# A routed two-layer network: another order of transposes and second layer in the first steps, and of ScalarE's products in the first stage

### What is the reference?

```python
x = rotate(x, theta, phi)                       # pairs (x0,x1) by theta, (x2,x3) by phi
h = layernorm(x) * ln_g + ln_b                  # over the 256 features
h = (h - h.mean(1)) * rsqrt(h.var(1) + 1e-8)    # over the 256 tokens of a sequence
h = h * (softplus(gamma) + 1e-8) + beta         # gamma, beta: a small network of the subject
probs = softmax(h_flat @ router_w)              # 4096 tokens, 8 experts
gates, idx = top_k(probs, 2); gates /= gates.sum()
hid = relu(h_flat @ exp_w1[e] + exp_b1[e])      # 256 -> 1024
eout = hid @ exp_w2[e] + exp_b2[e]              # 1024 -> 256
out = x + sum over the two experts of gate * eout
```

### What was edited?

In steps 2 and 3 TensorE runs the first layer, then the first half of the second layer, then the transposes, then the other half. In step 4 it runs first layer, second layer, transposes, and in step 5 second layer, transposes, first layer. VectorE and ScalarE follow with their parts of a step in a matching order. The copies of a tile's bias, gate and destinations (`tile_meta`) move on VectorE from the split of the hidden rows to the rounding of the tile's own rows, a step earlier. GpSimd issues the load of expert 2's weights behind the output scatters of tile 0 and no longer ahead of them.

In the first stage, for pairs 2 to 6, ScalarE computes the last two of the next pair's eight products behind the inverse roots and no longer ahead of them.

```diff
--- before.py
+++ after.py
@@ -326,9 +326,9 @@
             full = [g for g in range(len(GROUPS) - 1) if GROUPS[g][-1] == n - 2]
             return full[0] + 1 if full else 0
 
-        def first_before_next(s):
-
-            return isinstance(s, int) and 2 <= s <= 4
+        def at(s, *steps):
+
+            return isinstance(s, int) and s in steps
 
         def later(s, tile):
 
@@ -483,8 +483,6 @@
                                 out=sent, out_offset=bass.IndirectOffsetOnAxis(ap=slot_u[:, k, i:i + 1], axis=0),
                                 in_=rows[:, i, :], in_offset=None).then_inc(rows_sent[n % RB], 16)
 
-            pool.wait_ge(w_ready, 2)
-            load_expert(2)
 
             for i in range(3):
                 pool.wait_ge(x_out[i], 16 * len(range(i, PAIRS, 3)))
@@ -516,6 +514,9 @@
                             out=out, out_offset=bass.IndirectOffsetOnAxis(ap=dest[:, i, r:r + 1], axis=0),
                             in_=y[:, i % 2, r, :], in_offset=None, compute_op=ALU.add).then_inc(added[p], 16)
 
+                    if isinstance(t, int) and t == 0:
+                        pool.wait_ge(w_ready, 2)
+                        load_expert(2)
                     split = pool.value_load(table[0:1, T_SPLIT, bass.ds(t, 1)], min_val=0, max_val=1)
                     with pool.If(split > 0):
                         e = pool.value_load(table[0:1, T_EXPERT, bass.ds(t, 1)], min_val=0, max_val=E - 1)
@@ -560,9 +561,9 @@
             nc.scalar.activation(cs[:], co_arg[:], ACT.Sin).then_inc(trig, 1)
             act.wait_ge(trig, 2)
 
-            def products(n, j):
-
-                if j == 0:
+            def products(n, j, halves=(0, 1)):
+
+                if j == 0 and 0 in halves:
                     act.wait_ge(x_in[n % 2], 16 * (n // 2 + 1))
                     if n >= 2:
                         act.wait_ge(turned, n - 1)
@@ -572,11 +573,12 @@
                 b = 2 * n + j
                 src, dst, side = (v[:, 2 * j:2 * j + 2, :].rearrange("p i (g a r) -> p (i g) a r", a=2, r=2)
                                   for v in (xin[:, n % 2], xr[:, n % 3], z[:, n % 2]))
-                for a in range(2):
+                for a in halves:
                     last = nc.scalar.mul(dst[:, :, a, :], src[:, :, a, :], cs[:, a, b:b + 1])
                     if n >= 1:
                         last = nc.scalar.mul(side[:, :, a, :], src[:, :, a, :], sn[:, a, b:b + 1])
-                last.then_inc(scaled, 1)
+                if 1 in halves:
+                    last.then_inc(scaled, 1)
 
             def normalise(n):
 
@@ -646,8 +648,10 @@
             for n in range(2, PAIRS):
                 if n + 1 < PAIRS:
                     products(n + 1, 0)
-                    products(n + 1, 1)
+                    products(n + 1, 1, halves=(0,))
                 inverse_roots(n)
+                if n + 1 < PAIRS:
+                    products(n + 1, 1, halves=(1,))
                 normalise(n)
                 apply_norm(n - 1)
                 if routed_at(n):
@@ -691,13 +695,7 @@
                                 if k % 2 == 1:
                                     last.then_inc(hid_read, 1)
 
-                if first_before_next(s):
-                    evict()
-                    round_rows()
-                else:
-                    round_rows()
-                    evict()
-                if exists(s, 2):
+                def scale_out():
                     with if_real(act, s - 2, sure):
                         t, i = s - 2, (u - 2) % UNROLL
                         if later(s, 4):
@@ -716,6 +714,24 @@
                             slot = act.value_load(table[0:1, T_SLOT, bass.ds(t, 1)], min_val=0, max_val=1)
                             act.wait_ge(stage_in, (e + 2) * 32)
                             nc.scalar.copy(wts[:, bass.ds(slot * (2 * WE), WE)], stage[:]).then_inc(w_high, 1)
+
+                if at(s, 2, 3):
+                    evict()
+                    round_rows()
+                    scale_out()
+                elif at(s, 4):
+                    evict()
+                    scale_out()
+                    round_rows()
+                elif at(s, 5):
+                    scale_out()
+                    round_rows()
+                    evict()
+                else:
+                    round_rows()
+                    evict()
+                    if exists(s, 2):
+                        scale_out()
 
             tile_loop(act, step)
 
@@ -1025,14 +1041,14 @@
                             dve.wait_ge(hin_high, s + 1)
                             nc.vector.tensor_tensor(hin_lo[:, i, :], hin_ps[i], hin_hi[:, i, :],
                                                     ALU.subtract).then_inc(hin_low, 1)
+                            if later(s, 1):
+                                e = dve.value_load(table[0:1, T_EXPERT, bass.ds(s, 1)], min_val=0, max_val=E - 1)
+                                tile_meta(s, i, u % UNROLL, e, later(s, UNROLL))
 
                 def split_hid():
                     if exists(s, 1):
                         with if_real(dve, s - 1, sure):
-                            t, i, k = s - 1, (u - 1) % 2, (u - 1) % UNROLL
-                            if later(s, 2):
-                                e = dve.value_load(table[0:1, T_EXPERT, bass.ds(t, 1)], min_val=0, max_val=E - 1)
-                                tile_meta(t, i, k, e, later(s, 1 + UNROLL))
+                            t, i = s - 1, (u - 1) % 2
                             if later(s, 3):
                                 dve.wait_ge(l2_done, (t - 1) * ETB)
                             for h in range(2):
@@ -1043,17 +1059,7 @@
                                 nc.vector.tensor_tensor(hid_lo[:, i, cols], hid[:, cols], hid_hi[:, i, cols],
                                                         ALU.subtract).then_inc(hid_low, 1)
 
-                if first_before_next(s):
-                    split_hid()
-                    low_rows()
-                else:
-                    low_rows()
-                    split_hid()
-                if isinstance(s, int) and s == 1:
-                    dve.wait_ge(w_high, 2)
-                    low_first(slice(2 * WE, 2 * WE + DC * FF), stage[:, 0:DC * FF])
-                    low_first(slice(2 * WE + DC * FF, 3 * WE), stage[:, DC * FF:WE]).then_inc(w_ready, 1)
-                if exists(s, 2):
+                def sum_out():
                     with if_real(dve, s - 2, sure):
                         t, i = s - 2, (u - 2) % 2
                         e = dve.value_load(table[0:1, T_EXPERT, bass.ds(t, 1)], min_val=0, max_val=E - 1)
@@ -1067,6 +1073,29 @@
                             nc.vector.tensor_tensor(y_raw[:, i, r, :], y_ps[r][:, 0, :], y_raw[:, i, r, :],
                                                     ALU.add).then_inc(y_biased, 1)
 
+                if at(s, 1):
+                    low_rows()
+                    split_hid()
+                    dve.wait_ge(w_high, 2)
+                    low_first(slice(2 * WE, 2 * WE + DC * FF), stage[:, 0:DC * FF])
+                    low_first(slice(2 * WE + DC * FF, 3 * WE), stage[:, DC * FF:WE]).then_inc(w_ready, 1)
+                elif at(s, 3):
+                    split_hid()
+                    low_rows()
+                    sum_out()
+                elif at(s, 4):
+                    split_hid()
+                    sum_out()
+                    low_rows()
+                elif at(s, 5):
+                    sum_out()
+                    low_rows()
+                    split_hid()
+                else:
+                    low_rows()
+                    split_hid()
+                    if exists(s, 2):
+                        sum_out()
 
             step(0, 0, True)
             tile_meta(0, 0, 0, 0, False)
@@ -1247,13 +1276,7 @@
                                 with pe.Else():
                                     first_layer(1, w_ready, need)
 
-                if first_before_next(s):
-                    first()
-                    turn_rows()
-                else:
-                    turn_rows()
-                    first()
-                if exists(s, 2):
+                def second(between=None):
                     with if_real(pe, s - 2, sure):
                         t, i = s - 2, (u - 2) % 2
                         slot = pe.value_load(table[0:1, T_SLOT, bass.ds(t, 1)], min_val=0, max_val=1)
@@ -1270,6 +1293,25 @@
                                                         w_sides[:, bass.ds(slot, 1), 0, cols],
                                                         start=False, stop=(k == FC - 1), skip_group_check=True)
                             last.then_inc(l2_done, 1)
+                            if between is not None and r == 0:
+                                between()
+
+                if at(s, 2, 3):
+                    first()
+                    second(between=turn_rows)
+                elif at(s, 4):
+                    first()
```

(11 more changed lines are left out.)

### What does the profiler show before the change?

One profiled execution on the slowest core, in us unless ns is written; L12 is line 12 of the kernel. 1 busy time (PEld: TensorE's weight loads), 2 busy tenths in 40 slices (PEclk: granted clock), 3 DMA queues, 4 the chain that ended last, 5 costly groups with the idle time before them and its releaser, 6 DMA issues.

```text
span 563.2 us, 12338 instructions
## 1 busy us (share of the span) xinstructions
PE 503.6 (89%) x3417; PEld 469.4 (83%) x3418; DVE 346.1 (61%) x884; ACT 269.7 (48%) x573; POOL 296.3 (53%) x276
## 2 busy tenths in 40 slices
PE   0485767898699999999999999999999999999993
PEld 0484756798699999989999999999999999999992
DVE  4978788887445375466645565555736563755651
ACT  4788968234333534535344444545353445344431
POOL 3114678788422676387347732775268525743233
PEclk9999999999899999999999999999999999999997
DMA  4896544356832207406431452237222632042213
GB/s 119 259 349 203 184 163 129 105 184 193 253 54 40 41 22 208 57 19 178 84 47 29 148 115 38 38 101 150 50 38 56 178 66 40 22 59 33 27 19 40
DMA packets 41745, 58.25 MB, mean 103 GB/s; under 512 B 5504, under 2 KB 35328, under 8 KB 41568
## 3 DMA queue, kind: packets, MB, share of 16 engines
q0 software_dynamic: 18208, 35.27, 27.5%
q1 hardware_dynamic: 23168, 22.38, 13.4%
q10 hardware_dynamic: 320, 0.04, 0.0%
HBM read 32.40 MB, written 25.28 MB: 102 GB/s over the span
## 4 chain that ended last, share of the span: by engine, by line
PE 56%; POOL 10%; issue 8%; DVE 5%; ACT 5%; DMA 2%; ACTq 1%; DVEq 1%; SPq 0%; POOLq 0%
PE ps L1230 25%; PE ps L1267 19%; PE ps L1269 10%; POOL sent_rows L482 8%; POOL wts L528 3%; PE ps L1212 2%; DVE hid_hi L1041 2%; ACT hid L688 1%; DVE y_raw L1064 1%; DVE y_raw L1067 1%; DMA sent_rows<-rows,slot_u 1%; DMA got<-sent_rows 1%; ACT wts L718 1%; ACT h_t L597 1%; ACT z L585 1%
## 5 line engine op out<-in xcount | busy, mean ns | idle before, releaser
L1230 PE MATMUL ps<-hin_hi,wts 128*128 128x256 f32 x1184 | 220.4, 284 | 3.2 <-issue 1.7
L1267 PE MATMUL ps<-wts,hid_hi 128*128 x592 | 211.8, 398 | 0.5 <-DVE y_raw L1067 0.5
L515 POOL DMA_INDIRECT out_dram<-y,dest x74 | 117.9, 1593 | 164.4 <-ACT y L707 143.9
L1230 PEld LDWEIGHTS ps<-hin_hi,wts 128*128 128x128 f32 x1184 | 185.6, 190 | 4.3 <-issue 3.7
L1230 PE MATMUL ps<-hin_lo,wts 128*128 128x256 f32 x592 | 166.8, 282 | 0.0
L1269 PE MATMUL ps<-wts,hid_lo 128*128 x592 | 166.4, 281 | 0.0
L688 ACT ACTIVATE hid<-ps,b 128x256 f32<-128x256 f32 x296 | 113.5, 489 | 71.3 <-DVE dest L1018 59.8
L1267 PEld LDWEIGHTS ps<-wts,hid_hi 128*128 128x128 f32 x592 | 112.0, 189 | 26.5 <-issue 0.8
L1230 PEld LDWEIGHTS ps<-hin_lo,wts 128*128 128x128 f32 x592 | 112.6, 190 | 0.0
L707 ACT ACTIVATE y<-y_raw,gate 128x256 f32<-128x256 f32 x74 | 37.8, 510 | 155.8 <-DVE y_raw L1067 155.8
L1269 PEld LDWEIGHTS ps<-wts,hid_lo 128*128 128x128 f32 x592 | 112.2, 189 | 0.0
(11 more groups left out here) (181 smaller groups left out, 369.6 us busy)
## 6 DMA issues: line engine op xcount, KB each, us to landing
stage<-in_L_cond_exp_w_dram POOLq DMA_DIRECT2D x14, 1024.0 KB
got<-sent_rows SPq DMA_DIRECT2D x37, 265.0 KB, 3.2
xin<-in_x_dram SPq DMA_DIRECT2D x8, 512.0 KB, 5.6
out_dram<-xr SPq DMA_DIRECT2D x8, 512.0 KB, 3.6
sent_rows<-pad_rows SPq DMA_DIRECT2D x9, 265.0 KB, 4.2
out_dram<-y,dest POOLq DMA_INDIRECT x74, 3.9
hid<-in_L_cond_exp_w_dram POOLq DMA_DIRECT2D x1, 1024.0 KB, 8.3
first_w<-in_L_cond_exp_w_dram POOLq DMA_DIRECT2D x1, 1024.0 KB, 10.4
```

Of the source, the lines that this page charges most:

```text
L515: nc.gpsimd.indirect_dma_start(out=out, out_offset=bass.IndirectOffsetOnAxis(ap=dest[:, i, r:r + 1], axis=0), in_=y[:, i % 2, r, :], in_of ...
L1230: last = nc.tensor.matmul(hid_ps[:, k // 2, (k % 2) * ET:(k % 2 + 1) * ET], wts[:, off:off + P], part[:, i, tokens], start=(c == 0 and w = ...
L1267: nc.tensor.matmul(y_ps[r], hid_hi[:, i, tokens], w_sides[:, bass.ds(slot, 1), :, cols], start=(k == 0), stop=(k == FC - 1), skip_group_ch ...
```

### How long did it take before?

| | |
|---|---|
| time, median of 3 runs | 564.86 us (564.48 to 565.61) |
| profiled execution, its own time | 564.91 us |
| its span in the trace | 563.2 us |
| mean granted TensorE clock | 0.988 |
| PE busy | 503.6 us (89%) |
| DVE busy | 346.1 us (61%) |
| ACT busy | 269.7 us (48%) |
| POOL busy | 296.3 us (53%) |

### Did it help?

Run time went up by 1.9%.

| | before | after |
|---|---|---|
| time, median | 564.45 us (561.29 to 565.61) | 574.10 us (573.41 to 575.14) |
| profiled execution, its own time | 564.91 us | 573.57 us |
| its span | 563.2 us | 571.9 us |

The ratio is 1.0187, 95% interval 1.0154 to 1.022: slower by 1.9%, where 1.3% faster was forecast.

A forecast was written before the change was run, and what follows sets the result against it. From step 2 TensorE is nearly always at work, so the holes in its stream count. 564.9 us less 6.5 (step 4) and 1.0 (first stage) gave 557.4 us, range 555.0 to 561.0.

The forecast's parts named there:

- nothing behind step 5 should hand it back: Steps after step 5: none of the gain would be lost there, since TensorE stays dense to the end.
- The forecast's case for a loss: Steps 4 to 6: expert 2's later load or a VectorE or ScalarE wait delays TensorE, about 567 us; slower 0.04.
- Step 4, 6.5 us forecast: TensorE at step 4: tile 2's second layer fills the wait for tile 4's rows, removing waiting and slow matmuls, 6.5 us.
- First stage, 1.0 us forecast: ScalarE's inverse roots: late pairs gain 0.8 us each, early ones nothing; pairs 4 and 6 look late, counted 1.0 us.
- the 7.5 forecast: Whole kernel: the gain claimed from step 4, 6.5 us, and the first stage, 1.0 us.

### Why was the prediction wrong?

The kernel went from 564.45 to 574.10 us, where 557.4 was forecast and 555.0 to 561.0 given as the range. The forecast named the places where time would be gained, but missed their sizes, and passed over the line that loses it.

**The main cause: `tile_meta` a step earlier.** In step s TensorE transposes tile s and runs the first layer of tile s-1 and the second of tile s-2; VectorE copies, splits and sums for them in its own order. The copies of a tile's bias, gate and destinations moved ahead of the split of the hidden rows. For tiles 4 and up they first wait until the output scatters of the tile four places back have landed. GpSimd issues those scatters, and between them it splits an expert's weights, about 19 us at a time (185.1 to 204.4 us the first time), six times. In the kernel before, one step (about 11.8 us) later, the scatters had always landed. A step earlier they hadn't, six times: VectorE stood for 50.5 us in all, 4.4 to 9.7 us at a time, with the hidden rows and the sums of other tiles behind it in its order. Most of this TensorE had work enough to cover; what came through is 10.8 us of holes, where it was 0.8, and twice 1.5 us of matmuls at a lowered clock, 13 us of the 14.3 us by which the stretch from step 6 on grew (370.5 to 384.8 us). Of the remaining 1.3 us most lies in the same steps: each of the six takes 0.2 to 0.3 us more than an undisturbed one (11.7 to 11.8 us) with its hole and its slow matmuls added. With the copies of tiles 4 and up put back the changed kernel took 559.69 us, 14.4 less; with the copies alone moved, the kernel before took 580.19 us, 15.7 more. Both ways it is this one placement.

**The step that failed is "nothing behind step 5 should hand it back".** The forecast put the loss in all later steps at nothing, where it was 14.3 us. It was argued from TensorE being dense in the profile before. That density says that nobody was late there, not by how much each could be later. The change touched every one of the 37 steps through this copy, and its wait had to be priced: who issues the scatter, and what does that engine do in between. The page before had the number to ask about, 88.7 us of weight splitting on GpSimd, the engine that also issues the scatters:

```profile
L528 POOL TENSOR_TENSOR wts<-stage,wts 128x256 f32 x96 | 88.7, 924 | 32.3 <-POOL wts L528 18.8
```

The forecast's case for a loss named a wait of VectorE in the new order, but only in steps 4 to 6; the waits came at every weight split, the first of them in step 9. The Trainium skill, Trainium Architecture — The Big Picture, section Inside one NeuronCore, says that each engine runs its own instruction stream and meets the others only through semaphores; the trace agrees: VectorE's stream stood at one wait from 205.8 to 215.5 us, while TensorE went on and lost 0.81 us, when it needed the sums from behind that wait.

**Step 4, 6.5 us forecast.** The forecast added 4.3 us of waiting, 1.8 us of slow matmuls in the second layer and 0.4 us of slow transposes (by its own figures, 1.11 against 0.60 us, these are 0.5 us). The second layer of tile 2 was to fill the 4.31 us of waiting for the rows of tile 4. The mechanism is right, but the landing of the rows was taken as fixed, and the change moved it. With the load of expert 2's weights now issued behind tile 0's scatters, 1.3 us ahead of the rows' load and no longer 6.1, the rows took 8.28 us and not 4.36. From the end of tile 3's first layer to the transposes of step 6 TensorE had taken 24.7 us (147.5 to 172.2); it then took 22.2 (144.3 to 166.5): 2.5 us gained. With the load and the copies put back to their old places it took 17.6 us (144.1 to 161.7): 7.1 us gained, about the size forecast. So the load's later place, counted at nothing, costs 4 to 5 us (574.10 to 569.70 us with it alone put back, 559.69 to 554.91 with the copies back too). In the changed kernel the second half of the weights, issued at 141.2 us, took 9.9 us to land, so it was under way for about 7 of the rows' 8.3 us (144.0 to 152.3). With both put back it was issued at 137.2 us and took 8.9, so it overlapped the rows, issued at 143.3, for about 3 us. On the mechanism the Trainium skill, DMA: Bandwidth & Descriptors, section Queues, rings and completion order, says that each DMA engine takes turns, packet by packet, between the queues that have work for it; the two loads stand in different queues, GpSimd's and SyncE's, and a doubled landing time agrees with shared engines, though no run here looked at single packets.

**First stage, 1.0 us forecast.** The forecast gave 0.8 us to every pair whose inverse roots ScalarE reached late, named two such pairs, and counted 1.0 us for them. The placement of the two products behind the roots does what was said, but for three pairs. Pairs 2, 3 and 5 reached the roots late, not 4 and 6 as the forecast had it: VectorE's waits for their roots fell from 0.92, 1.42 and 1.39 us to 0.26, 0.59 and 0.56, 2.3 us in all. Before:

```profile
32.33 0.17 DVE L858 TENSOR_TENSOR sq<-rs 128x8 f32<-128x8 f32 x1 [0.92 <-ACT rs L618]
...
41.59 0.17 DVE L858 TENSOR_TENSOR sq<-rs 128x8 f32<-128x8 f32 x1 [1.42 <-ACT rs L618]
...
63.64 0.17 DVE L858 TENSOR_TENSOR sq<-rs 128x8 f32<-128x8 f32 x1 [1.39 <-ACT rs L618]
```

and after:

```profile
31.63 0.17 DVE L874 TENSOR_TENSOR sq<-rs 128x8 f32<-128x8 f32 x1 [0.26 <-ACT rs L620]
...
40.06 0.17 DVE L874 TENSOR_TENSOR sq<-rs 128x8 f32<-128x8 f32 x1 [0.59 <-ACT rs L620]
...
61.30 0.17 DVE L874 TENSOR_TENSOR sq<-rs 128x8 f32<-128x8 f32 x1 [0.56 <-ACT rs L620]
```

TensorE's first layer of tile 0 started at 106.15 us and not 108.29, 2.1 us earlier, and GpSimd's last row scatter at 135.64 and not 138.60. The forecast had looked at one late and one early pair and guessed the rest. TensorE was 3.2 us ahead at the end of tile 3's first layer; the other 1.1 us lie in steps 1 to 4, where a hole of 1.72 us ahead of tile 2's first layer is gone. That part wasn't isolated by a run.

**The sum as it came out.** About 5.7 us were gained up to step 6 and 14.3 lost behind it: 8.6 us, with the spans 8.7 us apart (563.2 and 571.9). With the copies of tiles 4 and up and the load left in their old places, the same reordering gains 9.6 us (564.47 to 554.91 us, ratio 0.9846, 0.9809 to 0.9883), which is 2.1 us more than the 7.5 forecast for it. That the 5.7 us gained up to step 6 in the changed kernel come near the 7.5 forecast is in part luck, as the two terms missed in opposite ways: step 4 gave 2.5 us for 6.5, and the stretch ahead of it 3.2 us for 1.0.

### What carries over to other kernels?

When a wait moves earlier in an engine's order, price what it waits for at its worst, not on average: find the engine that produces it and the longest other job that engine has in its stream. An off-path copy with a rare long wait belongs behind the work that the critical engine needs, and "the critical engine is always busy" says nothing of how much later its suppliers may be. And when a change fills a wait for a transfer, check whether the same change moves a large transfer next to it.

### What did the runs show of the hardware?

A hole of the same length cost TensorE its clock once and not another time. Behind a hole of 2.03 us in front of the same first layer, the changed kernel was granted 1.00 (2.4 GHz) and the layer took 5.96 us; the changed kernel with only the load of expert 2's weights in its old place was granted 0.67 on average over the first 4 us (0.50, which is 1.2 GHz, from 495.8 to 497.8 us), and took 7.48 us. In both, TensorE had run at 1.00 up to the hole. The two stretches of 4 us from the start of that layer, in this order, each from the table by stretch of its kernel:

```profile
498.80:502.80 4.00, 3.92 (x33) 3.93 (x34) 0.70 (x2) 2.61 (x6) 2.41 (x2) 1.00 0.18 19
```

```profile
493.80:497.80 4.00, 3.99 (x24) 3.99 (x25) 0.69 (x1) 1.86 (x4) 2.48 (x2) 0.67 0.20 21
```

The Trainium skill, TensorE: Matmul & The Clock Gate, Part 1, describes the clock as gated down by default and let go by activity, and calls the number of slow matmuls at a kernel's start variable from run to run; the two holes agree with such variability: with the same length, one cost 1.5 us of slow matmuls and the other none. In the kernel before with only the copies moved, two holes ahead of transposes did the same: behind the one of 2.56 us the second layer took 7.43 us (0.79 granted from 137.5 to 145.5 us), behind the one of 2.64 us it took 5.87 (1.00 granted from 154.3 to 160.4). So a hole of 2 to 3 us in this kernel is priced as its length with, possibly, 1.5 us more behind it.
